# Attention and FFN block: prologue, first and last steps reordered, attention outputs of slots 16 to 27 turned by DMA, value bias joined with the out projection's bias

## The chip, the cores and the metric

One core of a Trainium2 chip runs the whole program. The metric is device time in microseconds (us), the median of the runs shown; less is better.

## The reference, cut to what matters

The inputs are x (8, 256, 256), a context (8, 120, 256), four projections with biases and an FFN of width 704.

```python
def attn(q, c):                       # q: layernorm(x); H = 16 heads of D = 64
    qh = (q @ Wq + bq).reshape(b, n_q, H, D)
    kh, vh = (c @ Wk + bk).reshape(b, n_k, H, D), (c @ Wv + bv).reshape(b, n_k, H, D)
    scores = where(causal, -inf, einsum("bnhd,bmhd->bhnm", qh, kh))
    att = softmax(scores / sqrt(D))
    return einsum("bhnm,bmhd->bnhd", att, vh).reshape(b, n_q, H * D) @ Wo + bo
def ffn(x):                           # weights and activations rounded to 127 steps
    xq = act_fake_quant(x, clip_x)    # scale from the maximum of |x| over the whole tensor
    h = act_fake_quant(silu(xq @ wq(w_gate).T) * (xq @ wq(w_up).T), clip_down)
    return h @ wq(w_down).T
x = x + attn(layernorm(x), ctx); x = x + ffn(layernorm(x))
```

The rows of att sum to one, so that bv adds bv @ Wo to every row of the output.

## The kernel before

Attention runs over 32 **slots**: 4 pairs of batches times 8 pairs of heads. For precision every fp32 operand is split into two fp16 parts (hi, lo), and each product takes three matmuls (`three`). A slot n has these stages: `queries` and `keys_values` (projections into PSUM, then hi by ScalarE and lo by VectorE), `scores`, `row_maxima` (VectorE), `exps` (ScalarE), `split` of the probabilities into hi and lo (GpSimd, lines 561 and 564), a DMA transpose for each of two head groups (`turn_probabilities`, line 393), `weighted_values`, `divide` (VectorE, line 868), `transposed_outputs` (four fp32 transposes on TensorE, line 1251, then oT_hi by ScalarE, line 704, which adds bv, and oT_lo by VectorE, line 888), and from step 6 an `out_projection` each step, whose sum `add_out` puts on x.

The order of work is written out by hand. Every engine runs `step(g)` for g from -3 to 32, in program order. TensorE's step holds scores(g+1), queries(g+2), weighted_values(g-1), out_projection(g-6), keys_values(g+3), transposed_outputs(g-1). VectorE's holds row_maxima(g+1), the low parts of keys and values (g+2), divide(g-1), transposed_outputs(g-2), queries(g+2), add_out and the layernorm statistics of finished rows, then what tables such as LOW_STEPS, STATS_STEPS, WMAX_STEPS and PEAK_STEPS put into a step: low parts of weights (lines 831 and 1015), row statistics of x (804), maxima of FFN weights (963), the matrix of down scales (971), peaks (915). GpSimd also normalises, adds the bias to x (`add_bias`, 519) and rounds FFN weights. All DMAs but six small ones leave from SyncE (SP), in order. Semaphores tie the engines. The output bias is one matmul ahead of the steps (line 1168); the down scales are broadcast by a matmul in step 25 (line 1310) and copied by VectorE (983).

The prologue loads, turns context and x on TensorE, and splits the first chunks of the weights: GpSimd has `wk_low(0)` and three `weight_split`s, VectorE has Wv 0 and Wq 0. After step 32 come `last_out_slot`, second layernorm, a scale taken over all rows, twelve FFN units (gate, up, silu, product, peak), a second scale, and the down projection in eight half chunks: rounding by ScalarE (789) or VectorE (1111), clipping (1051), output (1101), and the sum with x on GpSimd (626) for five and on VectorE (1107) for three.

## Time and profile before

| | before |
|---|---|
| median of 3 runs (lowest, highest) | 278.04 us (277.4, 280.35) |
| the profiled execution | 280.0 us, span 277.8 us |
| busy: PE, DVE, ACT, POOL | 254.5 (92%), 231.3 (83%), 190.9 (69%), 206.1 (74%) us |
| chain that ended last, by engine | PE 55%, DVE 21%, POOL 10%, DMA 5%, ACT 4% |
| DMA | 32.90 MB, mean 118 GB/s |

PE is TensorE, DVE is VectorE, ACT ScalarE, POOL GpSimd. The span runs from the first to the last instruction; the profiled execution's own time has some 2 us around it. A busy share is an average over stages with different limits.

### The profile page before, as it was taken

To read this page: it belongs to the slowest core of one execution; us is meant where nothing else is said; L and a number is where in the kernel's file an instruction comes from. 1 tells how busy PE (TensorE), PEld (TensorE's weight loads), DVE (VectorE), ACT (ScalarE), POOL (GpSimd) and SP (SyncE) were. 2 spreads that over 40 slices of the span, in tenths; PEclk is the share of its full clock that TensorE was granted. 3 is DMA by queue.
4 is the path that set the end of the run, shared out by engine and by line. 5 is a ranking of instruction groups with operands and counts; after the bars stand their busy time and mean duration, and the time that the engine had idled before them with its cause. 6 is when DMAs were issued, how large, how long until landed. Compare 5 with 4: busy or idle time off the path is not lost.

```text
span 277.8 us, 8003 instructions
## 1 busy us (share of the span) xinstructions
PE 254.5 (92%) x3058; PEld 190.1 (68%) x3060; DVE 231.3 (83%) x462; ACT 190.9 (69%) x513; POOL 206.1 (74%) x253
## 2 busy tenths in 40 slices
PE   4986989889999999999999999999998978998792
PEld 4754766667888778888877888887777833443481
DVE  4857799888987899888899899788895776899896
ACT  2457799849778768886867776888882306995580
POOL 5886999977987879999896588987659026666091
PEclk9999799999999999999999999999999999999999
DMA  7974556998687994989786847548697100300035
GB/s 218 345 229 81 113 125 138 140 232 100 155 165 148 147 188 87 155 166 128 116 116 60 116 95 79 78 92 151 97 159 107 28 2 18 58 1 2 0 113 189
DMA packets 95491, 32.90 MB, mean 118 GB/s; under 512 B 84613, under 2 KB 95198, under 8 KB 95454
## 3 DMA queue, kind: packets, MB, share of 16 engines
q1 hardware_dynamic: 95340, 32.39, 62.8%
q8 instruction: 24, 0.39, 0.6%
q14 instruction: 13, 0.11, 0.1%
q10 hardware_dynamic: 50, 0.01, 0.0%
q0 software_dynamic: 64, 0.00, 0.0%
HBM read 9.45 MB, written 2.10 MB: 42 GB/s over the span
## 4 chain that ended last, share of the span: by engine, by line
PE 55%; DVE 21%; POOL 10%; DMA 5%; ACT 4%; issue 3%; ACTq 1%; SPq 0%; POOLq 0%; DVEq 0%
PE high L1134 24%; PE low L1134 10%; PE pv L1134 6%; PE low L1198 5%; DVE peaks L1081 4%; POOL prob L564 4%; PE low L1251 4%; DMA probT<-prob 3%; POOL prob L561 3%; DVE h L1087 2%; DVE y L1101 2%; PE low L1186 2%; DVE hq L1051 2%; DMA ctx_sb<-in_ctx 2%; ACT prob L668 1%
## 5 line engine op out<-in xcount | busy, mean ns | idle before, releaser
L564 POOL TENSOR_TENSOR prob<-prob 128x480 f16<-128x480 f32 x64 | 70.9, 1107 | 5.3
L668 ACT ACTIVATE prob<-low,exp_bias 128x120 f32<-128x120 f32 x256 | 71.2, 361 | 2.2 <-ACT exp_bias L662 0.2
L561 POOL TENSOR_SCALAR prob<-prob 128x480 f16<-128x480 f32 x64 | 40.4, 631 | 24.5 <-ACT prob L668 23.8
L857 DVE TENSOR_REDUCE low<-low 128x4 f32<-128x480 f32 x64 | 39.1, 657 | 13.5 <-PE low L1198 13.4
L1134 PE MATMUL high<-xT,Wq_hi 128*128 128x512 f16 x128 | 38.4, 382 | 0.3 <-DVE Wq_lo L831 0.3
L1134 PE MATMUL pv<-v_hi,probT 120*128 120x65 f16 x512 | 29.0, 193 | 2.0 <-DMA probT<-prob 1.7
L1134 PEld LDWEIGHTS pv<-v_hi,probT 120*128 120x128 f16 x512 | 26.7, 97 | 6.0 <-DMA probT<-prob 1.9
L1134 PE MATMUL low<-Wo_hi,oT_hi 128*128 128x256 f16 x108 | 29.5, 273 | 0.0
L1134 PE MATMUL low<-Wo_hi,oT_lo 128*128 128x256 f16 x108 | 29.4, 272 | 0.0
L1134 PE MATMUL low<-Wo_lo,oT_hi 128*128 128x256 f16 x108 | 29.4, 272 | 0.0
L683 ACT ACTIVATE k_hi<-high,bk_sb 128x240 f16<-128x240 f32 x32 | 14.8, 463 | 21.1 <-PE high L1134 21.0
L704 ACT ACTIVATE oT_hi<-low,bv_sb 128x512 f16<-128x512 f32 x32 | 22.1, 692 | 8.3 <-PE low L1251 8.2
L1134 PE MATMUL high<-Wv_hi,cT 128*120 128x256 f16 x128 | 26.9, 278 | 0.0
L1134 PE MATMUL pv<-v_lo,probT 120*128 120x65 f16 x256 | 26.8, 193 | 0.0
L1134 PEld LDWEIGHTS pv<-v_lo,probT 120*128 120x128 f16 x256 | 23.7, 98 | 3.4
L1134 PE MATMUL high<-cT,Wk_hi 128*128 128x240 f16 x128 | 22.2, 271 | 4.0 <-DVE v_lo L877 3.5
L883 DVE SCALAR_TENSOR_TENSOR q_lo<-high,bq_sb,q_hi 128x512 f16<-128x512 f32 x32 | 23.7, 742 | 1.9 <-ACT q_hi L674 1.9
L662 ACT ACTIVATE exp_bias<-low 128x4 f32<-128x4 f32 x64 | 12.0, 187 | 18.9 <-DVE low L857 18.8
L888 DVE SCALAR_TENSOR_TENSOR oT_lo<-low,bv_sb,oT_hi 128x512 f16<-128x512 f32 x32 | 23.7, 741 | 0.7 <-ACT oT_hi L704 0.7
L1134 PE MATMUL high<-xT,Wq_lo 128*128 128x512 f16 x64 | 24.3, 379 | 0.0
L868 DVE TENSOR_TENSOR o<-pv,rden 128x512 f32<-128x512 f32 x32 | 22.1, 691 | 1.1
L674 ACT ACTIVATE q_hi<-high,bq_sb 128x512 f16<-128x512 f32 x32 | 22.5, 704 | 0.6 <-PE high L1134 0.6
(199 smaller groups left out, 735.2 us busy)
## 6 DMA issues: line engine op xcount, KB each, us to landing
x_sb<-in_x SPq DMA_DIRECT2D x4, 512.0 KB, 3.7
out<-y SPq DMA_DIRECT2D x8, 256.0 KB, 2.1
Wk_stage<-in_L_xattn_Wk SPq DMA_DIRECT2D x4, 256.0 KB, 5.9
Wv_stage<-in_L_xattn_Wv SPq DMA_DIRECT2D x4, 256.0 KB, 6.1
Wq_stage<-in_L_xattn_Wq SPq DMA_DIRECT2D x4, 256.0 KB, 6.5
Wo_f<-in_L_xattn_Wo SPq DMA_DIRECT2D x1, 1024.0 KB, 9.6
probT<-prob SPq DMA_TRANSPOSE x64, 3.2
ctx_sb<-in_ctx SPq DMA_DIRECT2D x4, 240.0 KB, 3.8
```

The costliest lines, as they stand in the source:

```text
L561: nc.gpsimd.tensor_scalar(prob16[:, ring, hd, 0, :, 0:SK], prob[:, ring, hd], 1.0, 0.0, ALU.mult, ALU.add).then_inc(split_hi[hd], 1)
L564: nc.gpsimd.tensor_tensor(prob16[:, ring, hd, 1, :, 0:SK], prob[:, ring, hd], prob16[:, ring, hd, 0, :, 0:SK], ALU.subtract).then_inc(spli ...
L668: last = nc.scalar.activation(prob[:, ring, hd, u], S_bank[hd][:, u * SK:(u + 1) * SK], ACT.Exp, bias=exp_bias[:, ring, hd, u:u + 1], scal ...
L674: nc.scalar.activation(q[0][:, n % 2, :], A_bank[:, :], ACT.Identity, bias=bq_sb[:, n % SLOTS:n % SLOTS + 1]).then_inc(q_hi, 1)
L683: nc.scalar.activation(k[0][:, n % 2, :], C_bank[:, 0:2 * SK], ACT.Identity, bias=bk_sb[:, slot:slot + 1])
L704: nc.scalar.activation(oT[0][:, n % SLOTS, :], turned_view(n)[:, :], ACT.Identity, bias=bv_sb[:, n % SLOTS:n % SLOTS + 1]).then_inc(ot_hi, 1)
L857: nc.vector.tensor_reduce(S_bank[hd][:, 4 * SK:4 * SK + 4], S_bank[hd][:, 0:4 * SK].rearrange("p (u k) -> p u k", u=4), X, ALU.max).then_i ...
L868: nc.vector.tensor_tensor(o[:, :, :, :].rearrange("p u h d -> p h u d"), pv_all[:, :, :, 0:D], rden[:, :, :].unsqueeze(3).broadcast_to((P, ...
L883: nc.vector.scalar_tensor_tensor(out=q[1][:, n % 2, :], in0=A_bank[:, :], scalar=bq_sb[:, n % SLOTS:n % SLOTS + 1], in1=q[0][:, n % 2, :], ...
L888: nc.vector.scalar_tensor_tensor(out=oT[1][:, n % SLOTS, :], in0=turned_view(n)[:, :], scalar=bv_sb[:, n % SLOTS:n % SLOTS + 1], in1=oT[0] ...
L1134: last = nc.tensor.matmul(out_ap, lhs(a), rhs(b), start=start and n == 0, stop=stop and n == 2)
L1198: last = nc.tensor.matmul(S_bank[hd][:, u * SK:(u + 1) * SK], q[qa][rows, ring, at:at + P], k[ka][rows, ring, b * SK:(b + 1) * SK], start= ...
```

## The change

Slots 16 to 27 lose their TensorE transposes: ScalarE and VectorE split o into fp16 parts in SBUF (`outputs_hi`, `outputs_lo`), and SP turns both with one DMA transpose a slot, behind the two of the probabilities. bv leaves oT; instead eight fp32 matmuls, two in each of steps 0 to 3, add bv @ Wo to the output bias, from a copy of bv spread over 128 columns by GpSimd (`bv_wide`). In the prologue the biases are turned before the context, Wk 0's low part goes to VectorE and Wq 0's to GpSimd; the parts of Wk 3 go to ScalarE and VectorE, those of Wq 1 one or more steps earlier. Row statistics of x come in halves, and several tables move by a step or more. At the end, slot 28's transposes and slot 31's query part change places with their neighbours, slot 31's second split goes to ScalarE and VectorE, the last out projection is done by halves, and the down scales are broadcast after it. In the down projection the first rounding is by tiles, and GpSimd sums six half chunks. The diff, cut to its core:

```diff
@@ -51,12 +51,14 @@
+BY_DMA = range(16, 28)
...
-POOL_SUMS = 2 * CH - 3
+POOL_SUMS = 2 * CH - 2
...
-BY_VECTOR = (0, 2)
-WARM = (8, 12)
+BY_VECTOR = (0, 4, 5)
+TILED = 4
+WARM = (13, 11)
@@ -92,6 +94,7 @@
+        bv_wide = wg_f[:, 0:SLOTS * P // DM, :].rearrange("p t (s c) -> p (t s) c", c=P)
@@ -124,6 +127,7 @@
+        o16 = x16[:, :, :, :, :, :].rearrange("p i a k t c -> p i a (k t) c")
@@ -134,7 +138,7 @@
+        oT = sb("oT", [P, SLOTS, 2, TP, P], f16, attn)
@@ -252,6 +260,22 @@
+        def by_dma(n):
+            return n in BY_DMA
+        def n_direct(n):
+            return len([i for i in range(n + 1) if i not in BY_DMA])
+        def n_by_dma(n, ring=None):
+            return len([i for i in BY_DMA if i <= n and ring in (None, i % 2)])
+        def tile_at(t):
+            return t % QT * (TP // QT) + t // QT
@@ -279,28 +303,28 @@
+        XHI_STEPS = {1: (1, 0), 2: (1, 1), 9: (2, 0), 10: (2, 1), 14: (3, 0), 15: (3, 1)}
+        XLO_STEPS = {2: (1, 0), 3: (1, 1), 11: (2, 0), 12: (2, 1), 15: (3, 0), 16: (3, 1)}
+        W_STEPS = {-5: (("Wk", 0), ("Wv", 0), ("Wq", 0)), -4: (("Wq", 1),), -1: (("Wv", 2),), 0: (("Wq", 2), ("Wk", 3)),
+                   1: (("Wv", 3),), 2: (("Wq", 3),)}
+        LOW_STEPS = {-2: (("Wq", 1),), 0: (("Wv", 2),), 1: (("Wq", 2), ("Wk", 3)), 2: (("Wv", 3),), 3: (("Wq", 3),)}
...
-        WOLO_STEPS = {4: 0, 5: 1, 7: 2, 8: 3}
+        WOLO_STEPS = {4: 0, 5: 1, 8: 2, 9: 3}
...
-        STATS_STEPS = {-1: 1, 5: 2, 11: 3}
-        LN1_STEPS = {0: (1, 0), 1: (1, 1), 7: (2, 0), 8: (2, 1), 13: (3, 0), 14: (3, 1)}
+        STATS_STEPS = {-1: ((1, 0), (1, 1)), 6: ((2, 0),), 7: ((2, 1),), 10: ((3, 0),), 11: ((3, 1),)}
+        LN1_STEPS = {0: (1, 0), 1: (1, 1), 8: (2, 0), 9: (2, 1), 13: (3, 0), 14: (3, 1)}
...
-        XB_STEPS = {5: (0, 0), 6: (0, 1), 11: (1, 0), 12: (1, 1), 17: (2, 0), 18: (2, 1), 19: (3, 0), 20: (3, 1)}
+        XB_STEPS = {4: (0, 0), 5: (0, 1), 6: (1, 0), 7: (1, 1), 17: (2, 0), 18: (2, 1), 19: (3, 0), 20: (3, 1)}
+        BIAS_STEPS = {0: (0, 1), 1: (2, 3), 2: (4, 5), 3: (6, 7)}
...
-        LOAD_STEPS = {4: (0, 0), 7: (0, 1), 8: (1, 0), 11: (1, 1), 13: (2, 0), 14: (2, 1)}
+        LOAD_STEPS = {7: (0, 0), 8: (0, 1), 9: (1, 0), 11: (1, 1), 13: (2, 0), 14: (2, 1)}
@@ -387,11 +413,21 @@
-                sp.wait_ge(split_lo[hd], n + 1)
+                if n == NSLOT - 1 and hd == 1:
+                    sp.wait_ge(last_split_lo, 1)
+                else:
+                    sp.wait_ge(split_lo[hd], n + 1)
...
+            def turn_outputs(n):
+                sp.wait_ge(o16_lo, n_by_dma(n))
+                sp.wait_ge(out_done, n // TP * TP - SLOTS + TP)
+                sp.dma_start_transpose(oT[:, n % SLOTS].rearrange("p a u c -> p (a u) c"),
+                                       o16[:, n % 2].rearrange("p a u c -> p (a u c)")).then_inc(oT_in[n % 2], 16)
@@ -404,6 +440,8 @@
+                if by_dma(g - 1):
+                    turn_outputs(g - 1)
@@ -519,15 +557,15 @@
+            def first_query_low():
+                cols = slice(0, WC)
+                pool.wait_ge(w_hi, hi_count("Wq", 0))
+                nc.gpsimd.tensor_scalar(Wstage["Wq"][:, :, cols], Wstage["Wq"][:, :, cols], WSCALE, 0.0,
+                                        ALU.mult, ALU.add).then_inc(wq_scaled, 1)
+                pool.wait_ge(wq_scaled, 1)
+                nc.gpsimd.tensor_tensor(W16["Wq"][1][:, :, cols], Wstage["Wq"][:, :, cols], W16["Wq"][0][:, :, cols],
+                                        ALU.subtract).then_inc(wq_first_lo, 1)
@@ -543,12 +581,13 @@
-            wk_low(0)
+            pool.wait_ge(bias_scaled, 1)
+            nc.gpsimd.tensor_copy(bv_wide[:, :, :], bv_sb[:, :].unsqueeze(2).broadcast_to((P, SLOTS, P))).then_inc(bv_wide_done, 1)
+            pool.wait_ge(ln_done, 1)
@@ -567,12 +606,11 @@
-                    for hd in range(2):
+                    for hd in range(1 if g + 1 == NSLOT - 1 else 2):
...
-                if (g - 1) in STATS_STEPS:
-                    first_rstd(STATS_STEPS[g - 1])
-                if g == 1:
-                    wk_low(3)
+                for p, i in STATS_STEPS.get(g - 1, ()):
@@ -607,7 +645,7 @@
-            pool.wait_ge(xq_done, 2)
+            pool.wait_ge(xq_done, 3)
@@ -669,6 +710,12 @@
+            def last_high():
+                n, hd = NSLOT - 1, 1
+                act.wait_ge(exp_done[hd], n + 1)
+                act.wait_ge(pT_in[n % 2][hd], n_turned(n - 2))
+                nc.scalar.activation(prob16[:, n % 2, hd, 0, :, 0:SK], prob[:, n % 2, hd], ACT.Copy).then_inc(last_split_hi, 1)
@@ -700,9 +747,17 @@
-                act.wait_ge(ot_done, n + 1)
-                nc.scalar.activation(oT[0][:, n % SLOTS, :], turned_view(n)[:, :], ACT.Identity,
-                                     bias=bv_sb[:, n % SLOTS:n % SLOTS + 1]).then_inc(ot_hi, 1)
+                act.wait_ge(ot_done, n_direct(n))
+                nc.scalar.activation(oT[:, n % SLOTS, 0], turned_view(n).rearrange("p (u c) -> p u c", u=TP),
+                                     ACT.Copy).then_inc(ot_hi, 1)
+            def outputs_hi(n):
+                act.wait_ge(o_done, n + 1)
+                if n == BY_DMA[0]:
+                    act.wait_ge(xT_in, 32 * (PAIRS - 1))
+                if n_by_dma(n) > 2:
+                    act.wait_ge(oT_in[n % 2], 16 * n_by_dma(n - 2, n % 2))
+                nc.scalar.activation(o16[:, n % 2, 0], o[:, :, :, :].rearrange("p u h d -> p u (h d)"), ACT.Copy).then_inc(o16_hi, 1)
@@ -712,10 +767,14 @@
+                if by_dma(g - 1):
+                    outputs_hi(g - 1)
...
-                if live(g - 1):
+                if live(g - 1) and not by_dma(g - 1):
...
+                if g == NSLOT - 2:
+                    last_high()
@@ -733,9 +792,9 @@
-                if g == -2:
+                if g == 3:
...
-                    nc.scalar.activation(bo_all[:, :], PV_bank[1][:, 0:DM], ACT.Copy).then_inc(bo_done, 1)
@@ -749,6 +808,8 @@
+            act.wait_ge(wds_psum, 1)
+            nc.scalar.activation(wd_scale_all[:, :], O_bank[:, 0:DM], ACT.Copy).then_inc(wds_done, 1)
@@ -783,10 +844,10 @@
-            nc.scalar.activation(first_tile(hq, 1).bitcast(i16), first_tile(h, 1), ACT.Copy, scale=scales[:, 3:4]).then_inc(hr_done, 1)
-            for g in range(2 * CH):
-                if g not in BY_VECTOR:
-                    nc.scalar.activation(half_chunk(hq, g).bitcast(i16), half_chunk(h, g), ACT.Copy, scale=scales[:, 3:4]).then_inc(hr_done, 1)
+            for t in range(1, TILED):
+                nc.scalar.activation(first_tile(hq, t).bitcast(i16), first_tile(h, t), ACT.Copy, scale=scales[:, 3:4]).then_inc(hr_done, 1)
+            for g in range(3, 2 * CH):
@@ -841,16 +903,16 @@
-            aux(0)
-            first_normalise()
-            weight_low("Wv", 0, wv_lo)
-            aux(1, banks[3])
...
+            aux(0)
+            first_normalise()
+            weight_low("Wk", 0, wk_first_lo)
+            weight_low("Wv", 0, wv_lo)
+            aux(1, banks[3])
...
-            weight_low("Wq", 0, wq_lo)
@@ -884,10 +946,20 @@
-                dve.wait_ge(ot_hi, n + 1)
-                nc.vector.scalar_tensor_tensor(out=oT[1][:, n % SLOTS, :], in0=turned_view(n)[:, :],
-                                               scalar=bv_sb[:, n % SLOTS:n % SLOTS + 1], in1=oT[0][:, n % SLOTS, :],
-                                               op0=ALU.add, op1=ALU.subtract).then_inc(ot_lo, 1)
+                dve.wait_ge(ot_hi, n_direct(n))
+                nc.vector.tensor_tensor(oT[:, n % SLOTS, 1], turned_view(n).rearrange("p (u c) -> p u c", u=TP), oT[:, n % SLOTS, 0],
+                                        ALU.subtract).then_inc(ot_lo, 1)
+            def outputs_lo(n):
+                dve.wait_ge(o16_hi, n_by_dma(n))
+                nc.vector.tensor_tensor(o16[:, n % 2, 1], o[:, :, :, :].rearrange("p u h d -> p u (h d)"), o16[:, n % 2, 0],
+                                        ALU.subtract).then_inc(o16_lo, 1)
+            def last_low():
+                n, hd = NSLOT - 1, 1
+                dve.wait_ge(last_split_hi, 1)
+                nc.vector.tensor_tensor(prob16[:, n % 2, hd, 1, :, 0:SK], prob[:, n % 2, hd], prob16[:, n % 2, hd, 0, :, 0:SK],
+                                        ALU.subtract).then_inc(last_split_lo, 1)
@@ -1005,9 +1072,13 @@
+                if g == NSLOT - 2:
+                    last_low()
+                if by_dma(g - 1):
+                    outputs_lo(g - 1)
...
-                    name, c = LOW_STEPS[g]
-                    weight_low(name, c, {"Wq": wq_lo, "Wv": wv_lo}[name])
@@ -1106,22 +1177,26 @@
+            def by_vector(t):
+                nc.vector.tensor_scalar(first_tile(hq, t).bitcast(i16), first_tile(h, t), scales[:, 3:4], None, ALU.mult).then_inc(hv_done, 1)
+            by_vector(BY_VECTOR[0])
+            dve.wait_ge(hv_done, 1)
+            clipped(first_tile(hq, 0), hq_done)
+            for t in range(1, TILED):
+                dve.wait_ge(hr_done, t)
+                clipped(first_tile(hq, t), hq_done)
+                if t < len(BY_VECTOR):
+                    by_vector(BY_VECTOR[t])
+            dve.wait_ge(wds_done, 1)
+            for g in range(2, 2 * CH):
+                if g == 2:
+                    dve.wait_ge(hv_done, len(BY_VECTOR))
+                else:
+                    dve.wait_ge(hr_done, g + 1)
...
-                if g >= 2:
-                    output(g - 2)
+                output(g - 2)
@@ -1161,16 +1236,26 @@
+            pe.wait_ge(bias_in, 16 * 3)
+            nc.tensor.transpose(S_bank[1][:, 0:3 * SLOTS], bias_rows[:, :], ident[0:3 * SLOTS, 0:3 * SLOTS]).then_inc(bias_cols, 1)
...
+            def output_bias(g):
+                if g == 0:
+                    pe.wait_ge(bo_in, 16)
+                    pe.wait_ge(consts_done, 1)
+                    nc.tensor.matmul(O_bank[:, 0:DM], ones[0:1, :], bo_row[:, :], start=True, stop=False)
+                    pe.wait_ge(wo_in, 16)
+                    pe.wait_ge(bv_wide_done, 1)
+                for slot in BIAS_STEPS[g]:
+                    last = nc.tensor.matmul(O_bank[:, 0:DM], bv_wide[:, slot, :], Wo_f[:, slot, :], start=False, stop=slot == SLOTS - 1)
+                    if slot == SLOTS - 1:
+                        last.then_inc(bo_psum, 1)
@@ -1280,40 +1374,39 @@
-                for t in range(TP):
-                    last = three(out_view(NSLOT - TP + t), lambda a: oT[a][:, slot, t * P:(t + 1) * P],
+                for t in (2 * half, 2 * half + 1):
+                    last = three(out_view(NSLOT - TP + t), lambda a: oT[:, slot, a, tile_at(t), :],
...
-            def transposed_weight(g):
-                if g == WDS_STEP:
-                    pe.wait_ge(diag_done, 1)
-                    pe.wait_ge(out_added, outs_until(g))
-                    for kt in range(KT):
-                        last = nc.tensor.matmul(O_bank[:, kt * P:(kt + 1) * P], ones[:, :], diag[:, kt, :], start=True, stop=True)
-                    last.then_inc(wds_psum, 1)
+            def down_scales():
+                pe.wait_ge(diag_done, 1)
+                pe.wait_ge(out_added, NSLOT - TP)
+                for kt in range(KT):
+                    last = nc.tensor.matmul(O_bank[:, kt * P:(kt + 1) * P], ones[:, :], diag[:, kt, :], start=True, stop=True)
+                last.then_inc(wds_psum, 1)
@@ -1322,16 +1415,19 @@
+                if g in BIAS_STEPS:
+                    output_bias(g)
...
-                transposed_weight(g)
...
-            for i in range(1, HALF):
-                last_out_slot(i)
+            for half, i in ((0, 2), (1, 0), (1, 1), (0, 3), (1, 2), (1, 3)):
+                last_out(half, i)
+            down_scales()
```

## Rows read from the trace of the kernel before

**Rows 1.** The page's second part: granted TensorE clock in tenths, 40 slices of 6.9 us.

```profile
PEclk9999799999999999999999999999999999999999
```

**Rows 2.** Windows: stretch, us; PE, PEld, DVE, ACT, POOL busy; granted clock, DMA share, GB/s.

```profile
17.00:31.10 14.10, 11.10 (x131) 7.95 (x130) 9.64 (x21) 10.11 (x32) 10.62 (x14) 0.88 0.45 106
31.10:66.70 35.60, 31.63 (x457) 23.61 (x458) 31.05 (x61) 29.83 (x93) 31.48 (x37) 1.00 0.77 140
127.10:200.10 73.00, 73.00 (x1037) 59.27 (x1037) 63.94 (x128) 55.70 (x176) 58.67 (x77) 1.00 0.70 102
```

**Rows 3.** Timeline of PE: start, length, engine, line, operation, what, count.

```profile
167.86 0.60 PE L1251 MATMUL low<-ident,o 128*128 128x128 f32 x4
168.39 0.27 PE L1186 MATMUL low<-mask,identb 64*128 64x240 bf16 x1
```

**Rows 4.** Groups by form, 127.1 to 200.1: busy us, mean ns, idle before.

```profile
L1310 PE MATMUL low<-spare,ones 128*128 128x128 f32 x4 | 0.7, 287 | 0.0
L915 DVE TENSOR_REDUCE xpeak<-xh 128x1 f32<-128x1024 f32 x2 | 2.4, 1203 | 0.0
L963 DVE TENSOR_REDUCE wscale<-wd_f 128x2 f32<-128x1408 f32 x1 | 1.6, 1601 | 0.0
L971 DVE TENSOR_SCALAR spare<-ident,wscale 128x128 f32<-128x128 f32 x2 | 1.2, 659 | 0.0
L967 DVE TENSOR_SCALAR wscale<-wscale 128x14 f32<-128x14 f32 x1 | 1.0, 991 | 0.0
L963 DVE TENSOR_REDUCE wscale<-wu_f 128x3 f32<-128x768 f32 x1 | 0.9, 940 | 0.0
```

**Rows 5.** Timelines of DVE, ACT and POOL within one step (row maxima start at 163.35).

```profile
163.35 1.23 DVE L857 TENSOR_REDUCE low<-low 128x4 f32<-128x480 f32 x2
...
166.40 0.74 DVE L888 SCALAR_TENSOR_TENSOR oT_lo<-low,bv_sb,oT_hi 128x512 f16<-128x512 f32 x1
...
167.72 0.41 DVE L899 SCALAR_TENSOR_TENSOR x_sb<-low,x_sb 128x256 f32<-128x256 f32 x1
...
166.04 1.11 ACT L668 ACTIVATE prob<-low,exp_bias 128x120 f32<-128x120 f32 x4
168.68 0.69 ACT L704 ACTIVATE oT_hi<-low,bv_sb 128x512 f16<-128x512 f32 x1
...
167.24 0.59 POOL L561 TENSOR_SCALAR prob<-prob 128x480 f16<-128x480 f32 x1
167.91 1.10 POOL L564 TENSOR_TENSOR prob<-prob 128x480 f16<-128x480 f32 x1
```

**Rows 6.** Lines 831 and 1015: count, ns min/median/max, first and last start.

```profile
L831 DVE SCALAR_TENSOR_TENSOR Wq_lo<-Wq_stage,Wq_hi x4: 743/1232/1474, 13.8 to 46.3; 128x512 f16<-128x512 f32 x4
L1015 DVE SCALAR_TENSOR_TENSOR Wo_lo<-Wo_f,Wo_hi x4: 681/1057/1098, 52.2 to 77.4; 128x512 f16<-128x512 f32 x4
```

**Rows 7.** Line 393, the probabilities' transposes: SP's own ns, then us to landing.

```profile
L393 SPq DMA_TRANSPOSE probT<-prob x64: 1231/1232/2465, 22.9 to 211.3; - x64
...
DMA to landing us min/median/max: 3.0/3.2/5.4
```

**Rows 8.** The chain that ended last, in order: start, us, what; prologue and step 5.

```profile
22.36 1.04 DVE Wq_lo L831
23.41 1.33 DVE xstats L804 x4
...
51.07 4.96 DMA probT<-prob
```

**Rows 9.** The same chain at the end of attention.

```profile
210.17 1.10 POOL prob L564
...
217.12 1.73 PE high L1134 x16
```

**Rows 10.** Timeline of DVE at the end of the down projection.

```profile
271.52 0.98 DVE L1107 TENSOR_TENSOR y<-y,x_sb 128x512 f32<-128x512 f32 x1
...
274.59 0.69 DVE L1107 TENSOR_TENSOR y<-y,x_sb 128x512 f32<-128x512 f32 x1
```

133 lines of the change are left out of this document (61 added, 72 removed).

## The prediction

> **What bounds the kernel now.** I read the clock line, then busy time by stretch, then the chain of waits, then the engines inside one step. The clock line [rows 1] is to show that TensorE has its full clock from slice 6 on. The stretches [rows 2] show three regimes. Up to 31.1 TensorE works 11.10 of 14.10 us at a granted clock of 0.88. From 31.1 to 66.7 it works 31.63 of 35.60: 4.0 us are idle, with GpSimd (31.48) and VectorE (31.05) nearly as full. From 127.1 to 200.1, twelve steps of 6.08 us, it is busy for all of 73.00, and VectorE for 63.94. What leaves TensorE therefore counts in full in the middle, until VectorE's own path is longer, and counts for little in the first 66.7 us.
>
> **Middle (slots 16 to 27).** A slot's four transposes hold TensorE from 167.86 to 168.39 [rows 3], 0.53 us, so twelve give 6.4. The down scales' matmuls leave this stretch too, 0.7 busy [rows 4], of which I take 0.5. TensorE's floor is then 73.0 - 6.9 = 66.1, or 5.51 a step.
>
> VectorE doesn't get that short. In a step [rows 5] the row maxima start at 163.35 and ScalarE's last exps end at 167.15, +3.80. `outputs_hi` stands behind them on ScalarE and costs a copy like oT_hi's, 0.69, say 0.65: it ends at +4.45. VectorE's `outputs_lo` waits for it, and behind it in VectorE's order stand the next row maxima; ScalarE's next exps and TensorE's next weighted values wait for those. VectorE's other work in the step ends at 168.13 (167.72 + 0.41), partly waiting for TensorE, and 0.74 of it, oT_lo, goes. So the step is 4.45 + the time of `outputs_lo`.
>
> That time is the change's largest unknown. oT_lo reads PSUM; `outputs_lo` reads two SBUF operands. The nearest rows are the low parts of weights, also 512 columns of fp16 from two SBUF inputs [rows 6]: 681 to 743 ns when nothing is beside them, medians 1057 and 1232, at most 1474, the long ones beside GpSimd's work. At +4.45 GpSimd's L561 is just ending (167.83, +4.48) and L564 starts at +4.56 [rows 5], so that `outputs_lo` mostly finds a gap: I take 0.80. By sum: 12 x 5.25 = 63.0, plus VectorE's work that isn't in every step (peaks 2.4, maxima 1.6 and 0.9, diagonals 1.2, down scale 1.0: 7.1 [rows 4]), less 0.7 of lateness that a step carries on without harm (TensorE lets the row maxima be up to 168.39 - 0.53 - 163.35 = 4.51 from the start, where 3.80 are needed): 69.4. The gain is 73.0 - 69.4 = **3.6**. Bounds by the same sum: `outputs_lo` at 0.68 gives 68.0 (+5.0), at 1.06 72.5 (+0.5), at 1.47 77.4 (-4.4).
>
> Other sides of this edit. SP issues a third transpose a slot, 1.23 us of its own each [rows 7], so 3.7 of some 5.8 us, and the next slot's transposes stand behind it; they are wanted only after the next split. The turned outputs land about 3.2 us later and are read a step or more later: nothing. GpSimd's second split may start 0.6 later if `outputs_lo` has the port; probabilities are used a step on: nothing.
>
> Some 8 transposes of 128x128 a slot cost TensorE 0.53 us here [rows 3]. The Trainium skill, VectorE: DVE Perf Modes, "The three transpose paths", gives 390 ns for one 128x128 transpose on TensorE and 1309 ns by DMA; by that eight blocks would be an estimated 10.5 us of transfer a slot, and the change would gain nothing. The trace has the eight blocks of one head group landing 3.2 us after issue [rows 7], so it doesn't agree for a transfer spread over the DMA engines.
>
> **Prologue to 66.7.** Wq 0's low part leaves VectorE's chain ahead of the statistics, 1.04 [rows 8]: +1.0, since the same part on GpSimd takes the place of Wk 0's. Earlier first low parts: +0.6, an estimate from the spread of L831 (1.23 against 0.74 [rows 6]). Clock: 0.88 over 14.10 us is 3.4 us at the lower of the two levels (1.2 of 2.4 GHz), in a stretch in which TensorE is idle for 3.0 us; that costs 0.12 x 14.1 = 1.7 and should not recur. Against these, two fp32 bias matmuls in step 0 and more in steps 1 to 3. Four passes of 128 columns took 0.7 with their tail [rows 4], so one of 256 columns is 0.45: two in each of steps 0 to 3 are 0.9 each, 3.6 in all, plus a small one for the bias row. I charge step 0's as 1.3, with its waits. The other three add 2.7 to 31.63, which makes 34.3 of 35.6; the statistics in halves and `wk_low(3)` off GpSimd make room there. A transpose of the probabilities took 4.96 on the chain there [rows 8] against 3.2 by median; that may recur or not. I take 35.3, +0.3. Sum 1.0 + 0.6 + 1.7 - 1.3 + 0.3 = **+2.3**. Ends: without the clock's part, with the low parts at nothing, and with 1 us lost in steps 1 to 3, -1.3; with the matmuls in idle time, +3.3. `bv_wide` on GpSimd (1024 columns, about 1 us, an L564 has 480 in 1.10) stands ahead of its first low part, but what it waits for, the turned biases, comes early. Four more warming matmuls ahead of the first loads, the weights' parts of chunk 1 a step or more earlier on ScalarE and VectorE, the tables moved by a step and the two clips in ScalarE's queue fall into time in which these engines wait for loads or for each other: nothing, or about one of their operations (0.7) if that wait is gone.
>
> **End of attention, +1.2.** Slot 31's second split is on the chain with 1.10 for its low part alone [rows 9]; ScalarE and VectorE do both halves faster than GpSimd, about 0.5 (0 to 1.1). The last projection's 16 matmuls are 1.73, 0.108 each [rows 9]; by halves, six fewer stand behind the last wait of the first rows: 0.65. Slot 28's earlier transposes and slot 31's query part change places within a full TensorE: nothing.
>
> **Tail, +0.3 (0 to 1.0).** One of VectorE's sums, 0.98 beside GpSimd's work and 0.69 alone [rows 10], moves to GpSimd. GpSimd's sum and VectorE's next then use the same port, so 0.3. Down scales broadcast after attention fall in the time of the second layernorm: nothing, but they cost their 0.7 if that wait goes.
>
> **Sum.** 2.3 + 3.6 + 1.2 + 0.3 = 7.4 off the profiled 280.0 gives 272.6. That execution is 1.96 above the median 278.04, so the forecast is **270.6**. Less than about 1% (2.8 us) can't be told from no change.
>
> **The rivals**, as 278.04 less the gain:
> - B: `outputs_lo` meets GpSimd more often and takes 1.06, the median of L1015; middle +0.5, total 4.3: 273.7. For it: GpSimd is busy 58.67 of 73.0 [rows 2], and any drift of +-0.1 closes the gap. Chance 0.18.
> - C: `outputs_lo` at 0.68 with the extras in slack, so that TensorE's floor is reached (6.9), and the prologue's upper end 3.3: total 11.7, 266.3. Chance 0.10.
> - D: the prologue gives -1.3, as the clock falls again or the bias matmuls make TensorE late: total 3.8, 274.2. Chance 0.10.
> - F: the DMA engines are the bound. Their share of 0.70 [rows 2] is 51 us for some 27 transposes and a few loads, 1.9 each; twelve more make 51 + 23 = 74, over 69.4. Middle -1.0: 275.3. Against it: landing is 3.2 by median [rows 7], which leaves no queue, and the share counts packets that wait. Chance 0.10.
> - E, slower: `outputs_lo` comes just after L564 has started and waits it out in each slot, 1.10 + 0.69 = 1.79. Then 12 x 6.24 + 7.1 - 0.7 = 81.3, middle -8.3, total -4.5: **282.5**. It ends slower once `outputs_lo` takes over (73.0 + 3.8 + 0.7 - 7.1) / 12 - 4.45 = 1.42. No L831 or L1015 took more than 1.47 [rows 6]. Chance 0.07. The Trainium skill, SBUF — State Buffer, "SBUF: two separate sides", has the port pair of VectorE and GpSimd as an exclusive lock: an operation with two SBUF inputs blocks fully until a GpSimd operation that reads SBUF is over. The spread from 681 to 1474 ns [rows 6] agrees in part: it is a wait for less than a whole operation.
>
> The forecast keeps 0.45. The range runs from 265.8 (most of C) to 275.6 (B, D, most of F); outside are E, half of C and F's end, under 0.2. Faster by over 1%: the forecast whole, most of B and D, and nearly half of F, 0.81; within 1%: the rest of B, D, F and a little of E, 0.13; slower 0.06.
>
> **What would show it.** Row maxima of successive slots 16 to 27 should be 5.6 to 5.9 us apart (6.08 before), with TensorE idle for 0.2 to 0.4 a step ahead of scores or weighted values and the releaser VectorE. The median of `outputs_lo` should be 0.7 to 0.9. At 5.5 and no idle time, C holds; at 6.0 with 1.1, B; over 6.1 with 1.5 or more, E; with landings over 4 us and TensorE waiting for a DMA, F. The row maxima of slot 9 should start at 64.4 instead of 66.7, and the granted clock between 17 and 31 should be near 1; if it is again below 0.9 there, the prologue's 1.7 is wrong. The chain at the end should hold no second split on GpSimd. The forecast is wrong altogether if the middle is shorter by less than 2 us, or the stretch to 66.7 longer than before.

## The result, and the profile after

The changed kernel is faster, by less than half of what was forecast. The median of its 20 runs is 276.68 us, that of 20 runs of the kernel before 280.24 us; the ratio is 0.987, with a 95% interval of 0.984 to 0.991, so 3.5 us. The forecast was 270.6 us, the range 265.8 to 275.6: the measured time lies above it. Of the 6.1 us between 270.6 and 276.68, 2.2 come from the starting point (the three runs of before that the forecast was tied to had a median of 278.04, all 20 have 280.24) and 3.9 from the gain, 7.4 forecast and 3.5 measured.

The profiled execution of the changed kernel took 277.46 us (span 275.5). The clock line of its page, in tenths for 40 slices of the span:

```profile
PEclk9999999999999999999999999999999999999998
```

The low slice of [rows 1] is gone. The windows of the stretches of [rows 2] (stretch, us; PE, PEld, DVE, ACT, POOL busy; granted clock, DMA share, GB/s; the middle runs again from slot 18's row maxima to slot 30's):

```profile
17.00:31.10 14.10, 12.06 (x135) 7.97 (x134) 10.07 (x25) 11.00 (x37) 12.96 (x18) 1.00 0.61 121
123.20:194.00 70.80, 69.12 (x985) 53.66 (x986) 65.74 (x128) 54.50 (x176) 61.21 (x76) 1.00 0.84 138
```

The middle is 70.8 us instead of 73.0, and TensorE is no longer busy for all of it: VectorE's 65.7 of 70.8 are denser than its 63.9 of 73.0. The mean share of the DMA engines rose from 0.70 to 0.84.

One trace can be unlucky, so that both kernels were profiled once more (before_again, after_again below). The stages, read from the starts of the row maxima (lines 857 before and 919 after), the last matmul of attention and the peaks of the FFN, in us:

| stage | before | again | changed | again | forecast gain | gain (means) |
|---|---|---|---|---|---|---|
| start to slot 8's row maxima | 66.7 | 67.1 | 62.7 | 63.1 | 2.3 | 4.0 |
| to slot 18's | 60.4 | 60.4 | 60.5 | 60.9 | 0 | -0.3 |
| to slot 30's (middle) | 73.0 | 73.0 | 70.8 | 70.9 | 3.6 | 2.2 |
| to the last matmul of attention | 20.9 | 20.9 | 24.5 | 21.5 | 0.5 | -2.1 |
| to the first peak | 17.4 | 17.4 | 17.8 | 17.8 | 0.7 | -0.4 |
| to the last peak | 19.6 | 19.6 | 19.6 | 19.6 | 0 | 0 |
| to the end | 19.8 | 19.9 | 19.6 | 19.6 | 0.3 | 0.2 |

The gains add up to 3.6 us, which is what the medians show. By slot 30 the changed kernel is ahead by 5.9 us, as the forecast said (2.3 + 3.6). It loses 2.5 of that behind it. So the question is what happens after slot 30, and the chain of waits of the changed kernel names two pieces (start us, us, what):

```profile
199.40 0.73 PE pv L1209 x24
200.14 1.93 issue
202.06 1.47 PE low L1209 x12
...
206.44 0.67 DVE prob L961
207.11 0.02 issue
207.13 4.98 DMA probT<-prob
```

Between the weighted values of slot 29 and the out projection of step 30 the chain has 1.93 us of "issue", time for which the profile shows no cause. That out projection is the first that needs the turned outputs of slot 27. SP's own timeline shows them:

```profile
192.79 1.30 SPq L429 DMA_TRANSPOSE oT<-x  x1
194.18 2.66 SPq L422 DMA_TRANSPOSE probT<-prob  x2
196.94 1.28 SPq L429 DMA_TRANSPOSE oT<-x  x1
198.27 1.52 SPq L458 DMA_TRANSPOSE wuT<-up_int  x1
199.88 5.16 SPq L422 DMA_TRANSPOSE probT<-prob  x3
```

From 192.8 on SP issues without a pause. The outputs of slot 27 were ready at 193.57 (VectorE's part ran from 192.90 for 0.67) and are issued at 196.94, 3.4 us later, behind the probabilities of slot 29. They landed at 201.97, after 5.0 us, beside the up weights' transpose (198.27, issued next, 5.7 us to landing); TensorE went on at 202.06. A late issue alone is not the difference: slot 23's outputs, read at the same distance, were issued 3.1 us after they were ready, landed after 3.1 us, and were there 1.1 us before TensorE read them. Slot 30's probabilities wait behind both. Slot 31's second transpose then took 4.98 us, with the down weights' two issued right behind it, against 3.46 at the same place in the trace of before; TensorE was idle for 2.34 us ahead of it. With the 1.93 that is most of the loss.

The landings of line 429 (the turned outputs) over the whole kernel, and the times of `outputs_lo`:

```profile
DMA to landing us min/median/max: 3.1/3.4/5.0
```

```profile
L955 DVE TENSOR_TENSOR x<-o,x x12: 673/693/1493, 128.2 to 192.9; 128x512 f16<-128x512 f32 x12
```

### The profile page after: what moved, and what is told of

Read it like the earlier page. It is cut to its first block, busy times and chain, and to the rows that moved or that the text cites. A ratio compares the mean times of both kernels' runs of the same rounds, so it can differ in the third digit from the quotient of the medians.

```text
span 275.5 us, 7965 instructions
## 1 busy us (share of the span) xinstructions
PE 252.6 (92%) x3032; PEld 186.2 (68%) x3032; DVE 229.2 (83%) x464; ACT 188.6 (68%) x516; POOL 208.9 (76%) x249
## 4 chain that ended last, share of the span: by engine, by line
PE 48%; DVE 21%; ACT 11%; POOL 8%; issue 5%; DMA 4%; ACTq 1%; SPq 0%; POOLq 0%; DVEq 0%
PE high L1209 21%; PE low L1209 7%; PE pv L1209 6%; PE low L1283 6%; ACT prob L709 4%; DVE peaks L1152 4%; PE low L1342 3%; POOL prob L603 2%; DVE h L1158 2%; ACT hq L850 2%; DVE low L919 2%; PE low L1271 2%; DMA probT<-prob 2%; DMA bias_rows<-in_L_xattn_bv 1%; DVE x L955 1%
## 5 line engine op out<-in xcount | busy, mean ns | idle before, releaser
L603 POOL TENSOR_TENSOR prob<-prob 128x480 f16<-128x480 f32 x63 | 73.2, 1162 | 5.2
L600 POOL TENSOR_SCALAR prob<-prob 128x480 f16<-128x480 f32 x63 | 39.9, 633 | 16.8 <-ACT prob L709 15.7
L1209 PE MATMUL low<-Wo_hi,oT 128*128 128x256 f16 x216 | 39.7, 273 | 1.9 <-issue 1.9
L1209 PE MATMUL low<-Wo_lo,oT 128*128 128x256 f16 x108 | 29.4, 272 | 0.0
L1209 PE MATMUL high<-Wv_hi,cT 128*120 128x256 f16 x128 | 26.2, 273 | 0.0
L945 DVE SCALAR_TENSOR_TENSOR q_lo<-high,bq_sb,q_hi 128x512 f16<-128x512 f32 x32 | 23.7, 742 | 2.9 <-ACT q_hi L721 2.9
L1209 PEld LDWEIGHTS pv<-v_lo,probT 120*128 120x128 f16 x256 | 23.7, 98 | 3.4
L1209 PE MATMUL high<-cT,Wk_hi 128*128 128x240 f16 x128 | 21.6, 266 | 3.7 <-DVE v_lo L939 3.2
L1209 PEld LDWEIGHTS low<-Wo_hi,oT 128*128 128x128 f16 x216 | 21.0, 97 | 4.3 <-issue 2.0
L1283 PE MATMUL low<-k_hi,q_hi 64*128 64x120 f16 x256 | 22.7, 213 | 0.0
L1283 PE MATMUL low<-k_lo,q_hi 64*128 64x120 f16 x256 | 22.7, 213 | 0.0
```

The lines of the kernel that those rows point to most:

```text
L600: nc.gpsimd.tensor_scalar(prob16[:, ring, hd, 0, :, 0:SK], prob[:, ring, hd], 1.0, 0.0, ALU.mult, ALU.add).then_inc(split_hi[hd], 1)
L603: nc.gpsimd.tensor_tensor(prob16[:, ring, hd, 1, :, 0:SK], prob[:, ring, hd], prob16[:, ring, hd, 0, :, 0:SK], ALU.subtract).then_inc(spli ...
L945: nc.vector.scalar_tensor_tensor(out=q[1][:, n % 2, :], in0=A_bank[:, :], scalar=bq_sb[:, n % SLOTS:n % SLOTS + 1], in1=q[0][:, n % 2, :], ...
L1209: last = nc.tensor.matmul(out_ap, lhs(a), rhs(b), start=start and n == 0, stop=stop and n == 2)
L1283: last = nc.tensor.matmul(S_bank[hd][:, u * SK:(u + 1) * SK], q[qa][rows, ring, at:at + P], k[ka][rows, ring, b * SK:(b + 1) * SK], start= ...
```

## The experiments

All kernels below but before_again are edits of the changed kernel. "The changed kernel" has 0.987 of before in its 20 runs and 0.988 in the series of the first four experiments. Two identical kernels differ by up to 0.35% here (before_again against before: 1.0035, interval 1.0008 to 1.0062), so that the whole time decides only where more than 1 us is at stake. Between the two traces of each kernel most stages repeat within 0.4 us and decide finer. Two do not: the start (slot 0's row maxima at 16.9 to 18.7 us) and the stage behind slot 30, which took 24.5 and 21.5 us in the same kernel. For that stage the traces of all edits have to be read together.

**The changed kernel again** (after_again). 

> The changed kernel once more, for a second trace and as the partner of the others. Its first trace has 4.0 us gained by the row maxima of slot 8, 2.1 more by those of slot 30, and then 3.6 lost by the last matmul of attention. Theory Q (the queue): the loss is that TensorE stands still for 1.9 us in step 30 ahead of the out projection until the turned outputs of slot 27 land, which SP issued 3.4 us after they were ready, and that SP is behind with slot 30's and 31's probabilities. Then this trace shows the same idle stretch of TensorE, 1.5 to 2.5 us between the weighted values and the out projection at about 200 us. Theory L (luck): it was one slow landing (5.0 us), and this trace has under 0.5 us there. Time 0.987 of the kernel before, within 0.005, by both.

Ratio 0.988 (0.983 to 0.993). Slot 30's row maxima are at 194.8, as before within a microsecond, but the end of attention is 2.2 us earlier than in the first trace. Its chain has this instead of the two pieces (line 422 is the issue of a probabilities' transpose):

```profile
200.09 2.06 SPq L422
...
202.24 3.83 DMA probT<-prob
206.07 0.05 issue
206.12 0.54 PE pv L1209 x12
```

Slot 27's outputs landed in 3.3 us this time (200.46), and the idle stretch that theory Q asked for is not there: by its own sign, under 0.5 us, theory L holds for that wait. TensorE waited instead for slot 30's probabilities. The first were issued at 200.09, an issue of 2.06, and landed after 5.1 us (1.28 us idle); the second, issued at 202.24, cost 0.29 more. So SP is behind in both traces at the same place; which transfer is waited for, and for how long, differs from trace to trace.

The traces of the edits below show how often. Nine traces are of kernels with DMA slots and the weights' transposes in steps 26 to 31. Four (the first one, peak_spread, split_pool, xq_two) have the wait for slot 27's outputs, 1.5 to 2.0 us, with landings of 4.7 to 5.1. The other five (after_again, stats_whole, wmax_early, no_bias_mm and, with slot 27 back on TensorE, dma_to_26) wait 0.7 to 1.6 for slot 30's first probabilities. The stage takes 21.0 to 24.5 in these nine. Two of them (the first one and xq_two) also have 2.0 to 2.3 us ahead of slot 31's second weighted values.

**No slot by DMA** (no_dma).

```diff
-BY_DMA = range(16, 28)
+BY_DMA = ()
```

> The changed kernel with no slot turned by DMA; all 32 slots are transposed by TensorE, the rest of the change stays. Theory Q: the DMA slots gain 2.2 us up to slot 30 and lose about 1.9 or a little more behind it, so this kernel is 0 to 1 us slower than the changed one (0.987 to 0.991 of before). The forecast's own account (3.6 us from the middle) would have it 3.6 us slower, at 1.000 of before. Theory P (the prologue and the end alone carry the gain, the DMA slots cost): 1 us or more faster than the changed one, 0.983 or less.

Ratio 0.989 (0.985 to 0.992), 276.43 us against 275.65 of the changed kernel on the same chip. The middle is 72.5 us: the rest of the change, the down scales that left this stretch among it, is worth 0.5 there (the forecast had 0.5 for the down scales), and the twelve DMA slots 1.6. In the whole time the difference of the medians is 0.8, as theory Q has it, less than runs of five rounds can tell from nothing. Theory P and the forecast's own 3.6 are out.

**Slot 27 by TensorE** (dma_to_26).

```diff
-BY_DMA = range(16, 28)
+BY_DMA = range(16, 27)
...
-                    else:
+                    if not by_dma(m + HALF - 1):
                         pe.wait_ge(ot_lo, n_direct(m + HALF - 1))
```

> The changed kernel with slots 16 to 26 turned by DMA and slot 27 by TensorE. Theory Q: TensorE no longer waits at about 200 us for slot 27's outputs, so 1.9 less 0.5 for the transposes that come back, 1 to 1.5 us faster than the changed kernel (0.982 to 0.984 of before). Theory W (the landing of the last probabilities sets the end whatever comes before, since TensorE idles 2.3 us for it anyway): no difference, within 0.4 us.

Ratio 0.985 (0.980 to 0.989), 274.93 us, 0.7 under the changed kernel. That lies between Q's 1 to 1.5 and W's 0.4, and the two intervals overlap, so the time decides for neither. The middle gave back 0.4 (71.3), the stage after slot 30 went to 21.0.

**The weights' transposes late** (wt_late).

```diff
-        WT_STEPS = {26: (0,), 28: (1,), 30: (2,), 31: (3,)}
+        WT_STEPS = {30: (0, 1, 2, 3)}
```

> The changed kernel with the DMA transposes of the gate and up weights (steps 26 and 28) and of the down weights all issued in step 30, behind the last transposes of probabilities. SP then has three transposes a step and no more in steps 26 to 30. Theory Q: SP keeps up, slot 27's outputs are issued 2 to 3 us sooner and land in 3.3 instead of 5.0, the wait of 1.9 us goes, and slot 30's probabilities are not late: 1.5 to 3 us faster than the changed kernel (0.977 to 0.982 of before). Theory W: the last probabilities, 5.0 us in landing, are what ends attention, and with four weight transposes behind them they are as slow: within 0.5 us of the changed kernel, or slower by up to 1 if the weights come late for the FFN.

Ratio 0.982 (0.978 to 0.986), 274.34 us, 1.3 under the changed kernel on the same chip, a little less than the 1.5 to 3 expected; the intervals overlap, so that the stage has to carry the reading. Its chain behind slot 30 runs through the computation again, and the last landing is short:

```profile
202.46 0.60 POOL prob L600
203.06 0.07 issue
203.14 1.11 POOL prob L603
...
204.26 1.26 SPq L422
...
205.61 3.32 DMA probT<-prob
```

SP's timeline at the same place:

```profile
196.49 1.28 SPq L429 DMA_TRANSPOSE oT<-x  x1
198.35 8.55 SPq L422 DMA_TRANSPOSE probT<-prob  x4
```

Slot 27's outputs were issued 2.1 us behind slot 30's row maxima (2.9 and 2.4 in the two traces of the changed kernel), not the 2 to 3 us sooner that had been expected, and landed after 3.1. Slot 30's first probabilities were issued 3.9 behind them instead of 5.9 and 5.3. The stage takes 20.9 us, what it took before the change, and 21.0 and 21.1 in the two later kernels with late weights' transposes and DMA slots, against 21.0 to 24.5 in the nine traces above; TensorE's waits in it add up to 1.1 or 1.2 us in these three, 1.7 and 4.5 in the two traces of the changed kernel. This is the loss behind slot 30: a third transpose a slot, with the weights' transposes among them, is more than SP and the DMA engines pass on in time. Which of the two is the bound no run separates, since moving a transpose takes it off both.

**The kernel before again** (before_again, one round). 

> The kernel before once more, unchanged, for a second trace. In its first trace step 5 took 8.27 us instead of the 5.7 beside it, with a transpose of probabilities 5.0 us in landing on the chain, and attention behind slot 30's row maxima took 20.9 us. If that stall belongs to the kernel, the step from slot 6's to slot 7's row maxima is again over 7.5 us and slot 8's start at 66 to 67; if it was one slow landing, they start at 64 to 65, and the gain of the prologue and first steps is 1 to 2 us and not 3.7 to 4.0.

280.28 us. Step 5 took 8.28 us, slot 8's row maxima are at 67.1, and the second probabilities of slot 5 landed after 4.90 us (4.96 in [rows 8]). The stall belongs to the kernel. It is shown on VectorE in the trace of before (the wait ahead of the reciprocal, then what stands in the step):

```profile
56.73 0.21 DVE L864 RECIPROCAL rden<-pv 128x8 f32<-128x8 f32 x1 [1.46 <-PE pv L1134]
...
58.90 1.07 DVE L1015 SCALAR_TENSOR_TENSOR Wo_lo<-Wo_f,Wo_hi 128x512 f16<-128x512 f32 x1
59.89 1.39 DVE L804 BATCH_NORM_STATS2 xstats<-x_sb 128x6 f32<-128x256 f32 x4
61.31 0.38 DVE L807 BATCH_NORM_AGGREGATE xmv<-xstats 128x2 f32<-128x6 f32 x4
61.61 1.20 DVE L857 TENSOR_REDUCE low<-low 128x4 f32<-128x480 f32 x2
```

**Statistics whole in step 5** (stats_whole).

```diff
-        STATS_STEPS = {..., 6: ((2, 0),), 7: ((2, 1),), ...}
+        STATS_STEPS = {..., 5: ((2, 0), (2, 1)), ...}
```

> The changed kernel with the row statistics of x's third pair whole in VectorE's step 5, behind a low part of Wo, as before the change. Both traces of the kernel before have 8.3 us in that step (slot 6's to slot 7's row maxima), the changed kernel 5.4. Theory S (the halves made room: VectorE's step 5 held 1.07 of Wo_lo and 2.0 of statistics in one piece): the step takes 7 to 8 us again, slot 8's row maxima start 1.5 to 2.3 us later, and so does the end. Rival D (the stall came from a transpose of probabilities 5.0 us in landing, and TensorE waited 1.0 for it): under 0.5 us, unless such a landing shows.

Step 5 takes 6.8 us instead of 5.4, and the next 5.0 instead of 6.0: slot 8's row maxima are only 0.1 to 0.4 later. The ratio is 0.993 (0.989 to 0.997), but the trace has its loss behind slot 30 (23.7 us), where the edit has no part. Steps 5 and 6 took 13.4 us before and 11.5 in the changed kernel, 11.8 here: of the stall of 1.9 the statistics alone bring back 0.4. Theory S, with 1.5 to 2.3, is a miss; the 0.4 lies inside rival D's 0.5, but no run takes the late landing away by itself, so that D is not shown either. In the kernel before the statistics stood behind the late landing (1.46 of wait, then 1.8 of statistics), and the two together may be the stall.

**Six of eight bias matmuls left out** (no_bias_mm): the output bias lacks these six slots' share of bv @ Wo.

```diff
-                for slot in BIAS_STEPS[g]:
+                for slot in [s for s in BIAS_STEPS[g] if s in (0, SLOTS - 1)]:
```

> The changed kernel with only the first and the last of the eight fp32 bias matmuls (six slots' share of bv @ Wo is left out of the output bias). The forecast charged 1.3 us for step 0 and 0.3 for steps 1 to 3. The changed kernel's steps 0 to 3 take 6.2, 5.9, 5.8 and 5.8, its steps 4 and 5 without such matmuls 5.4. Theory B (TensorE is the bound there, and each pair costs some 0.4 to 0.8 a step): slot 5's row maxima start 1.2 to 2 us earlier, and the end with them if nothing is late next. Rival G (GpSimd and VectorE pace these steps): slot 5's row maxima move by under 0.5 us.

From slot 0's to slot 5's row maxima it takes 27.2 us, 29.0 in the trace of peak_spread, which started as late (slot 0's at 18.4 and 18.5): 1.8 us for six, so by proportion 2.4 for eight, where 1.3 + 0.3 had been charged. Theory B holds to slot 8 (1.8 there as well). Up to slot 18 0.9 of it was gone again (61.6 instead of 60.7), and the whole time (0.985, 0.981 to 0.990) doesn't differ from the changed kernel's by what can be measured.

**VectorE's maxima earlier** (wmax_early).

```diff
-        WMAX_STEPS = {14: (0, 0, 3), 15: (0, 3, 6), 16: (1, 0, 3), 17: (1, 3, 6), 19: (2, 0, 2)}
+        WMAX_STEPS = {12: (0, 0, 3), 13: (0, 3, 6), 14: (1, 0, 3), 15: (1, 3, 6), 16: (2, 0, 2)}
```

> The changed kernel with VectorE's maxima of the FFN weights in steps 12 to 16 instead of 14, 15, 16, 17 and 19, so that none is in a step whose outputs are turned by DMA. Theory V (VectorE is the bound from step 17 to 28, its work outside the common step counts in full): the middle from slot 18's to slot 30's row maxima gets shorter by 1.6 of the 70.8 us (the maxima of w_down; that of w_up is in step 17, ahead of it) and, if steps 12 to 16 keep their 6.04 us, the time by 1.5 to 2.5. Rival T (TensorE's 5.5 a step is as near a bound, or the maxima make steps 12 to 16 late by as much): under 0.5 us.

Both maxima left the middle, 2.5 us of VectorE's work, and the middle became 0.6 longer (71.5); the ratio is 0.991 (0.989 to 0.994). ScalarE's waits in the middle show a new one:

```profile
ACT x L760 <- DMA xT<-x: 2.9, 1, 2.9
```

`outputs_hi` of slot 16 writes the buffer from which the last part of x is being turned, and x's parts came later. Apart from that step, TensorE's period was shorter in one step only (5.60 instead of 5.91, behind the maximum of w_down). Theory V had 1.6 less, a miss. But the run does not show that this work is free: the new wait made one period 1.1 us longer, and the shorter one gave back 0.3, so that 0.3 of the 2.5 is what the middle gains outside the wait.

**The first pair's peak in step 20** (peak_spread).

```diff
-        PEAK_STEPS = {23: 0, 26: 1}
+        PEAK_STEPS = {20: 0, 26: 1}
```

> The changed kernel with VectorE's peak of the first pair (1.21 us) in step 20 instead of step 23. TensorE's step, from scores to scores, is 5.60 at its floor in the middle of the changed kernel (6.04 before), 5.7 to 6.0 in six steps, and 7.43 once, behind step 23, in which VectorE has the peak and 1.4 us of the down scales' diagonals. Theory V (VectorE's extra work is what ends the wait there, and a step that has only one piece of it swallows that): the long step is 6.2 to 6.4, the middle and the end 0.8 to 1.2 us shorter. Rival U (the extra work costs the same in any step of the middle): step 20 grows by what step 23 loses, under 0.3 us.

The middle is 69.7 us, 1.2 less, and the step of 7.43 became 5.99; two steps of 5.9 and 5.6 grew to 6.0. Theory V holds for this step, in which VectorE had three pieces in a row in the changed kernel, ahead of the next row maxima:

```profile
163.39 0.69 DVE L955 TENSOR_TENSOR x<-o,x 128x512 f16<-128x512 f32 x1 [0.61 <-ACT x L760]
164.00 1.31 DVE L1043 TENSOR_SCALAR spare<-ident,wscale 128x128 f32<-128x128 f32 x2
165.23 1.21 DVE L987 TENSOR_REDUCE xpeak<-xh 128x1 f32<-128x1024 f32 x1
166.36 1.21 DVE L919 TENSOR_REDUCE low<-low 128x4 f32<-128x480 f32 x2
```

The whole time didn't show it (0.987, 0.981 to 0.992): this trace started 1.3 us later than after_again's and has 22.9 us behind slot 30.

**Slot 31's second split on GpSimd** (split_pool): the four places at which the change has it on ScalarE and VectorE, undone. 

> The changed kernel with slot 31's second split of the probabilities back on GpSimd. The forecast had 0.5 us (0 to 1.1) for that edit. Theory E (the edit is worth what was forecast): 0.3 to 1.0 slower than the changed kernel. Theory Q: SP is behind by then and issues slot 31's first transpose 1.2 to 2.4 us after its split, so that the second one's time is hidden in part: 0 to 0.4 slower.

Ratio 0.989 (0.985 to 0.994), 275.22 us; 21.6 us from slot 30's row maxima to the last matmul. The changed kernel itself has 21.5 and 24.5 there, so that the run shows no loss from undoing the edit, as Q has it, but cannot put a size on it.

**GpSimd's FFN rounding earlier** (xq_two).

```diff
-            pool.wait_ge(xq_done, 3)
+            pool.wait_ge(xq_done, 2)
```

> The changed kernel with GpSimd's wait ahead of its rounding for the FFN set back from the third to the second rounded part of x (xq_done 2). From the FFN scale to the first peak took 10.1 us before and 11.2 after, with GpSimd starting 1.97 and 3.14 us behind the scale. Theory F (the FFN front): it is this wait, so the first peak is again at 10.1 to 10.4 behind the scale and the time is 0.8 to 1.1 us under the changed kernel's (0.983 to 0.985 of before). Rival G (GpSimd's rounding takes VectorE's port, so that the first units start later by what the product gains): same time within 0.3 us, and VectorE's rounding of 1024 columns beside it takes 0.76 instead of 0.43.

From the last matmul of attention to the first peak it takes 16.75 us, 17.8 in the four other traces of the first series: 1.07, as expected. The changed kernel's timeline of GpSimd shows why:

```profile
228.29 1.11 POOL L651 TENSOR_SCALAR xh<-xh,scales 128x1024 f32<-128x1024 f32 x1 [6.38 <-DVE xq L1122]
...
233.43 5.18 POOL L659 TENSOR_TENSOR h<-up_sb,sil 128x1024 f32<-128x1024 f32 x2
```

The same two lines of xq_two:

```profile
228.63 1.11 POOL L651 TENSOR_SCALAR xh<-xh,scales 128x1024 f32<-128x1024 f32 x1 [5.21 <-DVE xq L1122]
...
234.39 2.37 POOL L659 TENSOR_TENSOR h<-up_sb,sil 128x1024 f32<-128x1024 f32 x1 [0.82 <-ACT up_sb L843]
```

In the first GpSimd starts 3.14 us behind the scale (at 225.15), goes from rounding to the product without a pause and needs 5.18 for two products. In the second it starts 1.97 behind the scale (226.66), waits 0.82 for ScalarE, and a product takes 2.37. The median didn't move (0.989, 0.984 to 0.994): this trace started 1.4 us later than after_again's (slot 0's row maxima at 18.7 and 17.2) and lost 2.8 more behind slot 30. An edit worth 1 us is covered by such differences, so the next kernel joins three.

**Three edits together** (best_c): late weights' transposes, the rounding earlier, the peak in step 20. 

> The changed kernel with three of these edits together: the weights' DMA transposes behind the last probabilities (1.3 to 1.6 us faster by itself), GpSimd's FFN rounding from the second rounded part (1.07 us less from the last matmul of attention to the first peak), and the first pair's peak in step 20. If Q, F and V hold and add up: 3.2 us off the changed kernel, 272.3 to 273 or 0.973 to 0.976 of before. If F's gain is lost behind the FFN, as its own medians let one think: 0.977 to 0.981.

272.43 us, ratio 0.975 (0.971 to 0.980), 7.1 us under before on its chip, the lowest of all. The middle is 69.7, the stage behind it 21.0, the one to the first peak 16.8: all three edits hold and add up.

**The same without DMA slots** (best_c_no_dma; `BY_DMA = ()` again). 

> The kernel with the three edits (weights' transposes behind the last probabilities, GpSimd's FFN rounding earlier, first pair's peak in step 20) and no slot turned by DMA. Theory Q: with the queue clear, the DMA slots keep what the middle gives: 72.5 less 69.7, so this kernel is 2.3 to 3 us slower than the one with the three edits and DMA slots (275 or 0.984 of before). Rival: turning by DMA is worth nothing in the whole time as in the changed kernel (0.3 to 0.8 us), and the three edits alone make the gain: within 1 us of it.

275.30 us, ratio 0.986 (0.981 to 0.990), 2.9 us slower than best_c, by the ratios as well, and 2.5 slower than best_d (below) on the same chip. The middle is 72.5, as in no_dma. So turning the outputs by DMA is worth 2.9 us here and showed 0.8 in the changed kernel. Not all of the difference is the queue's: the middle gains 2.8 by DMA slots here and 1.6 there, since the peak in step 20 is worth 1.2 only with them. The rest, 0.9, is hardly more than such medians can differ by. In the stage behind slot 30 the changed kernel with and without DMA slots has 24.5 and 21.5 against 21.6, these two have 21.0 against 21.5: with the late weights' transposes the DMA slots no longer cost anything there.

**And with slot 27 by TensorE** (best_d; BY_DMA is range(16, 27), as in dma_to_26). 

> The kernel with the three edits and slot 27 by TensorE instead of DMA. With the weights' transposes late, slot 27's outputs land in time, so Theory Q expects nothing of this but the transposes that come back, 0.4 slower. If the wait in step 30 was still there in part: up to 0.5 faster.

272.80 us, ratio 0.977 (0.974 to 0.981): the same as best_c within what can be told, 0.5 more in the middle, 21.1 behind it. With the weights' transposes late, best_c has no wait for slot 27's outputs that this edit could take away.

## Why the prediction was wrong, point by point

**SP's queue** is the step that failed. The prediction counted the third transpose, 3 x 1.23 us of 5.8 a step [rows 7], and costed what stands behind it, and the landing of the turned outputs, at nothing. In steps 26 and 28 SP also issues weights' transposes of 1.5 us, landings beside them take about 5 us, and the next issues up to 2.5. The prediction looked at the average step only, not at the steps that carry an extra transfer, and those come last, where there is little slack: slot 27's outputs landed 1.8 us too late in one trace and 0.35 us in time in the other. By the two traces that is 2.1 us lost on average (0.6 and 3.6) where 0.5 had been expected as gain; wt_late, without the extra transfers, has the stage at 20.9 again. Rival F (the DMA engines as the bound) was wrong for the middle, with landings of 3.4 by median, and had TensorE waiting for a DMA at the end; whether the DMA engines or SP is short there stays open. The Trainium skill, VectorE: DVE Perf Modes, "The three transpose paths", has DMA as the slower path for a block; eight blocks landed after 3.1 to 5.0 us here, which was no loss for slots 16 to 26. Slots 19 and 23, read at the same distance as slot 27, landed 1.9 and 1.1 us before they were read.

**The middle's sum** was mis-sized, 3.6 forecast, 2.2 measured. The term that missed is `outputs_lo`: 0.89 us by mean (eight times about 0.69, four times 1.03 to 1.49) instead of 0.80, 1.1 us over twelve. With 0.89 the sum gives 70.5 for 70.8 measured. But its form was wrong too, so that this agreement is luck in part. TensorE's own period is 5.60, not 5.51, since a slot's four transposes give back 0.44 of the 0.53 read from [rows 3] (no_dma 6.04, DMA slots 5.60 at best). And VectorE's 7.1 us of extra work don't count in full: peak_spread moved 1.2 by three steps and gained all of it, and wmax_early gained 0.3 of 2.5 outside its own wait. A single piece is mostly hidden behind TensorE's 5.60 or 6.04; several in one step are not.

Rivals B and E had the right mechanism for four of twelve slots. These are the ones whose `outputs_lo` began while GpSimd's L603 was running. Slot 20 (GpSimd, then VectorE):

```profile
151.31 1.09 POOL L603 TENSOR_TENSOR prob<-prob 128x480 f16<-128x480 f32 x1
151.46 1.49 DVE L955 TENSOR_TENSOR x<-o,x 128x512 f16<-128x512 f32 x1
```

Each of the four ended 0.55 us behind the end of L603 (151.31 + 1.09 = 152.40, 151.46 + 1.49 = 152.95), and so did every longer one in after_again. In the other eight slots `outputs_lo` took 0.67 to 0.71 and L603, which then started inside it, 1.41 to 1.45 instead of 1.10. So the later one waits for what is left of the earlier: 0.3 to 0.8 us here and never a whole 1.10, which is why rival E's 1.79 did not come. The Trainium skill, SBUF — State Buffer, "SBUF: two separate sides", calls the shared port a lock that the first to start holds for its whole instruction; the trace agrees, with these durations.

**The prologue** was better than forecast: 4.0 instead of 2.3. Right: the clock. Between 17 and 31.1 us the granted clock was 0.88 and 0.89 in the two traces of before, which is 3.4 and 3.1 us at the lower of TensorE's two levels, and 1.00 in the two of the changed kernel; that is the 1.7 of the sum. Why it no longer fell was not tried. Slot 2's row maxima are about 3 earlier by the means (2.0 had been summed up). Missed: the step 5 stall, a term of up to 1.9 us, which the prediction had called something that "may recur or not". It sits in both traces of before and in none of the changed kernel. Which of the moved tables takes the late landing away was not tried. Missed the other way: eight bias matmuls cost 2.4 by the time of slot 5, not 1.6.

**The end of attention and the FFN front.** The last projection by halves is worth its 0.65: from the last matmul to the FFN scale 7.29 us before and 6.62 after. The split of slot 31 was put at 0.5, and split_pool shows no gain from it; a gain of 0.5 would not stand out in that stage. GpSimd's later wait (`xq_done` 3) was costed at nothing, "a few tenths either way", and costs 1.07.

**The tail**: 0.2 instead of 0.3.

**The reference point.** Three runs of before had 278.04, the profiled execution 280.0. The prediction took the sum down by 1.96 to meet the three. The two traces of before (280.0 and 280.4) and 20 runs (280.24) show that the profiled execution was the typical one.

## What to carry to other kernels

When work moves from an engine to a DMA, follow the issuing queue (here SP's) step by step up to the last step that uses it, with every rare transfer in it, and move the rare ones behind the last one that is waited for. Look for steps in which an engine near its bound has two pieces of extra work, and spread them. A wait that is set one part later costs nothing only as long as the engine behind it isn't the one whose result comes next.
